# Weights prepared through PSUM, x loaded from a layout by block, and layer 0 run three blocks ahead

**Trace summary.** The page is one execution under the profiler, slowest core; times in us unless marked ns, Lnnn a source line. Parts: engine busy times, 40 slices in busy tenths (PEclk is TensorE's granted clock), DMA queues, the critical chain, the costliest instruction groups (busy, mean ns, idle before and its releaser), DMA issues.

```text
span 2753.7 us, 52170 instructions
## 1 busy us (share of the span) xinstructions
PE 2634.0 (96%) x17732; PEld 2615.0 (95%) x17732; DVE 1966.7 (71%) x2721; ACT 1519.2 (55%) x2261; POOL 2159.2 (78%) x1376
## 2 busy tenths in 40 slices
PE   0599999999999999999999999999999999999998
PEld 0589999999999999999999999999999999999996
DVE  3367777777777777777777777777687777777772
ACT  2355555555555555555555555555565555555552
POOL 6468888887888888877788888887787777787771
PEclk9899999999999999999999999999999999999999
DMA  4454444455444445445544444444554444444330
GB/s 127 113 134 128 117 125 128 117 127 129 127 125 125 123 118 127 126 114 129 137 119 126 125 119 123 125 127 116 131 135 114 128 121 121 120 123 127 100 108 22
DMA packets 420310, 332.34 MB, mean 121 GB/s; under 512 B 209462, under 2 KB 336630, under 8 KB 419939
## 3 DMA queue, kind: packets, MB, share of 16 engines
q1 hardware_dynamic: 415055, 326.44, 45.5%
q0 software_dynamic: 4992, 2.57, 0.7%
HBM read 306.96 MB, written 21.89 MB: 119 GB/s over the span
## 4 chain that ended last, share of the span: by engine, by line
PE 90%; POOL 3%; issue 3%; DMA 2%; DVE 1%; ACT 1%; SPq 0%; POOLq 0%; ACTq 0%; DVEq 0%
PE acc_C L755 28%; PE acc_A L755 27%; PE acc_C L757 13%; PE acc_A L757 12%; PE acc_B L755 6%; POOL z_low L445 3%; PE acc_B L757 3%; DMA x_shifted<-w_swapped 1%; DMA x_three_times<-x_transposed_dram 0%; DVE weights L596 0%; PE acc_B L782 0%; PE acc_C L777 0%; ACT z_high L479 0%; DMA x_repeated<-w 0%; PE x_spread L777 0%
## 5 line engine op out<-in xcount | busy, mean ns | idle before, releaser
L445 POOL TENSOR_TENSOR z_low<-z_full,z_high 128x768 fp32r<-128x768 f32 (+3 forms) x1216 | 2001.3, 1673 | 521.8 <-ACT z_high L479 515.0
L479 ACT ACTIVATE z_high<-z_full 128x768 fp32r<-128x768 f32 (+3 forms) x1216 | 937.2, 776 | 665.6 <-PE acc_A L757 219.7
L755 PE MATMUL acc_C<-weights,z_high 128*128 128x400 f32 (+1 forms) x3982 | 1177.0, 364 | 8.8 <-DVE z_low L662 4.8
L755 PE MATMUL acc_A<-weights,z_high 128*128 128x400 f32 x3968 | 1172.8, 363 | 10.8 <-POOL z_low L445 10.8
L757 PE MATMUL acc_C<-weights,z_low 128*128 128x200 f32 (+1 forms) x3982 | 1016.5, 255 | 0.0
L757 PE MATMUL acc_A<-weights,z_low 128*128 128x200 f32 x3968 | 1012.4, 255 | 0.0
L649 DVE TENSOR_TENSOR z_full<-x_spread,hidden_repeated 128x768 f32<-128x768 f32 x896 | 824.6, 948 | 244.1 <-issue 176.9
L757 PEld LDWEIGHTS acc_C<-weights,z_low 128*128 128x128 f32 (+1 forms) x3982 | 762.7, 192 | 0.0
L757 PEld LDWEIGHTS acc_A<-weights,z_low 128*128 128x128 f32 x3968 | 759.7, 191 | 0.0
L755 PEld LDWEIGHTS acc_A<-weights,z_high 128*128 128x128 f32 x3968 | 746.6, 188 | 13.7 <-issue 9.4
L755 PEld LDWEIGHTS acc_C<-weights,z_high 128*128 128x128 f32 (+1 forms) x3982 | 749.7, 188 | 10.1 <-issue 5.9
(11 more groups left out here) (57 smaller groups left out, 553.4 us busy)
## 6 DMA issues: line engine op xcount, KB each, us to landing
hidden_repeated<-hidden_dram_B SPq DMA_DIRECT2D x320, 240.0 KB
hidden_repeated<-hidden_dram_A SPq DMA_DIRECT2D x320, 240.0 KB
x_shifted<-x_transposed_dram SPq DMA_DIRECT2D x192, 273.0 KB
x_repeated<-x_transposed_dram SPq DMA_DIRECT2D x384, 120.0 KB
hidden_dram_B<-hidden_transposed SPq DMA_DIRECT2D x256, 32.0 KB
hidden_dram_A<-hidden_transposed SPq DMA_DIRECT2D x256, 32.0 KB
x_repeated<-x_transposed_dram SPq DMA_DIRECT2D x128, 60.0 KB
x_three_times<-x_transposed_dram SPq DMA_DIRECT2D x192, 39.0 KB
```

What stands on the lines that cost most here:

```text
L445: pool.tensor_tensor(zl[0:k, s, 0:n, :], full_of(*key)[0:k, 0:n, :], zh[0:k, s, 0:n, :].bitcast(f32), ALU.subtract).then_inc(low_pool, 1)
L479: act.activation(zh[0:k, s, 0:n, :], full_of(*key)[0:k, 0:n, :], ACT.Copy).then_inc(zh_done, 1)
L755: pe.matmul(acc[acc_of(kind, i)][:, e, 0:2 * UNITS], high, weights[0:k_high, w, :], start=(q == 0 and u == 0), stop=False)
```

**Old kernel.**

| what | value |
|---|---|
| time, median of 3 (lowest to highest) | 2755.43 us (2754.36 to 2759.95) |
| the profiled execution: its own time, its span | 2755.46 us, 2753.7 us |
| TensorE matmul, busy | 2634.0 us (96%) |
| GpSimd / VectorE / ScalarE, busy | 2159.2 us (78%) / 1966.7 us (71%) / 1519.2 us (55%) |
| the chain that ended last | TensorE 90%, GpSimd 3%, issue 3%, DMA 2%, VectorE 1% |
| mean granted TensorE clock | 0.993 of full speed |

**Computes.**

```python
e = stack([tbl_f[ids[:, f]] for f in range(39)], axis=1)       # x: (512, 39, 32)
hidden = x = e
for i in range(3):                                              # LAYER_SIZE = 200, 200, 200
    z = einsum('bmd,bnd->bmnd', x, hidden).reshape(B, -1, D)
    cur = relu(einsum('bcd,co->bod', z, Ws[i]) + bs[i][None, :, None])
    if i < 2:
        hidden, direct = cur[:, :100, :], cur[:, 100:, :]
    else:
        direct = hidden = cur
    finals.append(direct)
z = sum(concatenate(finals, axis=1), axis=-1)                   # (512, 400)
h = relu(concatenate([z, dense_ctx], axis=1) @ W_top1 + b_top1)
h = relu(h @ W_top2 + b_top2)
y = h @ W_top3                                                  # (512, 1)
```

**Modification.** It touches the preparation, the layout of x in DRAM, and the order of the first steps.

- The two packed arrays of layer 0's weights have 128 rows in place of 118. ScalarE copies each staged chunk of weights into PSUM, and VectorE subtracts from that copy; chunks have 5 tiles in place of 8, in 9 staging places in place of 4.
- `x_transposed_dram` is laid out by block, with 64 rows of fields (39, then the first 25 again). A block's shifted x comes in 1 transfer in place of 3, its threefold x in 1 in place of 3, its repeated x in 3 in place of 5.
- The fields are repeated by a ScalarE copy before the transposition. The 16 stores of the first turned x are issued half by SyncE and half by ScalarE.
- Layer 0 runs three blocks ahead. The first three blocks have x homes of their own (`x_shifted`, `hidden_repeated`, `x_repeated`); their loads are issued one behind the other, and their outputs are evacuated at places of their own.
- VectorE's large memsets and the transposition come behind the weights, as before; the memset of `pooled` joins them, and that of `x_repeated` is cut to small ones.

The diff, cut to its core:

```diff
-AHEAD = 2
+AHEAD = 3
...
-W_CHUNK = 8
+W_CHUNK = 5
...
+W0_PARTS = ((0, W_CHUNK), (W_CHUNK, T0))
...
+EARLY_EVAC = {("B", -3): (-2, QB), ("B", -2): (0, QB), ("B", -1): (0, QB + 2)}
+EARLY_USER = {("B", -1): ("B", -3), ("B", 0): ("B", -2), ("C", 1): ("B", 0)}
+EARLY_ACC = {("B", -3): "B", ("B", -2): "C", ("B", -1): "B", ("B", 0): "C"}
...
-        x2_dram = nc.dram_tensor("x_transposed_dram", [2 * F, BLOCKS, COLS], f32, kind="Internal").ap()
+        x2_dram = nc.dram_tensor("x_transposed_dram", [BLOCKS, FP, COLS], f32, kind="Internal").ap()
...
-        GW = W_CHUNK * UNITS
-        stage = [v.rearrange("p (t o) -> p t o", o=UNITS)
-                 for v in (zf_flat[:, 0:GW], zf_flat[:, GW:2 * GW], xb_flat[:, 0:GW], hr_flat[:, 0:GW])]
-        w0_stage = [v.rearrange("p (t o) -> p t o", o=UNITS)
-                    for v in (zf_flat[:, 2 * GW:2 * GW + T0 * UNITS], xs_flat[:, 0:T0 * UNITS])]
+        GW, W0W = W_CHUNK * UNITS, T0 * UNITS
+        pooled_flat = pooled[:, :, :].rearrange("p a c -> p (a c)")
+        homes = [(zf_flat, 2 * W0W), (xb_flat, 0), (xb_flat, GW), (hr_flat, 0), (hr_flat, GW), (xs_flat, 0),
+                 (pooled_flat, 0), (zf_flat, 0), (zf_flat, GW)]
+        stage = [v[:, at:at + GW].rearrange("p (t o) -> p t o", o=UNITS) for v, at in homes]
+        w0_stage = [zf_flat[:, n * W0W:(n + 1) * W0W].rearrange("p (t o) -> p t o", o=UNITS) for n in range(2)]
...
+        w_ps = [v[:, 0:GW].rearrange("p (t o) -> p t o", o=UNITS)
+                for v in [acc[k][:, :, :].rearrange("p e n -> p (e n)") for k in "ABC"] + [xps_flat]]
+        x_homes = {("B", -2): hr_flat, ("B", -1): xb_flat}
+        x_homes = {k: (v[:, 0:T0 * COLS].rearrange("p (t c) -> p t c", c=COLS), v[:, T0 * COLS:(T0 + 1) * COLS])
+                   for k, v in x_homes.items()}
...
+        def x_quarters(n, quarters):
+
+            views = []
+            for pb in quarters:
+                for fb in range(FP // 32):
+                    for e in range(DB):
+                        at = x2_dram[SUB_BLOCKS * n:SUB_BLOCKS * n + 1, 32 * fb:32 * fb + 1, e * P + 32 * pb:e * P + 32 * pb + 1]
+                        views.append((bass.AP(x2_dram.tensor, at.offset, [[COLS, 32], [FP * COLS, SUB_BLOCKS], [1, 32]]),
+                                      xt[32 * pb:32 * pb + 32, e:SUB_D:DB, fb, :]))
+            return views
...
-            sp.dma_start(w0_stage[0][0:K0 + 1, :, :], w0_direct).then_inc(w0_loaded, 16)
-            sp.dma_start(w0_stage[1][0:K0 + 1, :, :], w0_swapped).then_inc(w0_loaded, 16)
+            sp.dma_start(w0_stage[0], w0_direct).then_inc(w0_loaded, 16)
+            sp.dma_start(w0_stage[1], w0_swapped).then_inc(w0_loaded, 16)
             for n in range(W_CHUNKS):
-                if n >= 4:
-
-                    sp.wait_ge(w_high, 1 + n - 3)
-                    sp.wait_ge(w_low, 1 + n - 3)
                 t0, t1 = W_CHUNK * n, min(2 * LT, W_CHUNK * n + W_CHUNK)
-                sp.dma_start(stage[n % 4][:, 0:t1 - t0, :], w12[:, t0:t1, :]).then_inc(stage_loaded[n % 4], 16)
+                if n in (W0_FREES, W0_FREES + 1):
+
+                    sp.wait_ge(w_added, len(W0_PARTS))
+                if n >= len(stage):
+
+                    sp.wait_ge(w_high, 3 + n - len(stage))
+                    sp.wait_ge(w_staged, 3 + n - len(stage))
+                sp.dma_start(stage[n % len(stage)][:, 0:t1 - t0, :], w12[:, t0:t1, :]).then_inc(stage_loaded[n], 16)
...
             def store_x(n):
 
                 sp.wait_ge(x_turned, n + 1)
-                for pb in range(4):
-                    for fb, rows in ((0, 32), (1, F - 32)):
-                        for v in range(2):
-                            r = F * v + 32 * fb
-                            at = x2_dram[r:r + 1, SUB_BLOCKS * n:SUB_BLOCKS * n + 1, 32 * pb:32 * pb + 1].offset
-                            dst = bass.AP(x2_dram.tensor, at, [[BLOCKS * COLS, rows], [P, SUB_D], [1, 32]])
-                            sp.dma_start(dst, xt[32 * pb:32 * pb + rows, :, fb, :]).then_inc(x_stored, 16)
+                for dst, src in x_quarters(n, range(4) if n else range(2)):
+                    sp.dma_start(dst, src).then_inc(x_stored, 16)
 
             def load_shifted(i):
 
                 if not exists("B", i):
                     return
                 n = block_of("B", i)
+                shifted, three = x_homes.get(("B", i), (xs, a3))
                 sp.wait_ge(x_stored, 16 * X_STORES * (n // SUB_BLOCKS + 1))
-                if n == 0:
-                    sp.wait_ge(ones_ready, 1)
+                if i < 0:
+                    sp.wait_ge(ones_ready, 3)
                 else:
 
-                    sp.wait_ge(z_done, Z["B", i - 1, QB - 1])
-                for c in range(SPT):
-                    at = x2_dram[c:c + 1, n:n + 1, 0:1].offset
-                    src = bass.AP(x2_dram.tensor, at, [[BLOCKS * COLS, F], [SPT * BLOCKS * COLS, T0], [1, COLS]])
-                    sp.dma_start(xs[F * c:F * (c + 1), :, :], src).then_inc(xs_loaded, 16)
-                    sp.dma_start(a3[F * c:F * (c + 1), :], x2_dram[0:F, n, :]).then_inc(a3_loaded, 16)
+                    sp.wait_ge(z_done, Z["B", i - 1 if i else -AHEAD, QB - 1])
+                at = x2_dram[n:n + 1, 0:1, 0:1].offset
+                sp.dma_start(three[0:K0, :], bass.AP(x2_dram.tensor, at, [[COLS, F], [0, SPT], [1, COLS]])
+                             ).then_inc(a3_loaded[n % AHEAD], 16)
...
+                sp.dma_start(shifted[0:K0, :, :].rearrange("p t c -> p (t c)"), bass.AP(x2_dram.tensor, at, [[COLS, F], [T0 * COLS, SPT], [1, T0 * COLS]])
+                             ).then_inc(xs_loaded[n % AHEAD], 16)
...
-                row = BLOCKS * COLS
-                for j in range(J):
-                    src = bass.AP(x2_dram.tensor, x2_dram[j:j + 1, n:n + 1, 0:1].offset,
-                                  [[J * row, FULL // NC], [0, NC], [1, COLS]])
-                    sp.dma_start(xb[0:FULL, s, j, :], src).then_inc(xb_loaded[kind], 16)
-                last = x2_dram[F - J:F - J + 1, n:n + 1, 0:1].offset
-                sp.dma_start(xb[FULL:P, s, 0:J, :], bass.AP(x2_dram.tensor, last, [[0, P - FULL], [row, J], [1, COLS]])
+                    sp.wait_ge(ones_ready, 4)
+                rows = xb[:, s, 0:J, :].rearrange("p j c -> p (j c)")
+                x_block = x2_dram[n:n + 1, 0:1, 0:1]
+                sp.dma_start(rows[0:FULL, :], bass.AP(x2_dram.tensor, x_block.offset,
+                                                      [[J * COLS, FULL // NC], [0, NC], [1, J * COLS]])
                              ).then_inc(xb_loaded[kind], 16)
-                sp.dma_start(xb[0:EX, s, J, :], bass.AP(x2_dram.tensor, last, [[row, J], [0, 2 * G], [1, COLS]])
+                last = x_block.offset + (F - J) * COLS
+                sp.dma_start(rows[FULL:P, :], bass.AP(x2_dram.tensor, last, [[0, P - FULL], [1, J * COLS]])
+                             ).then_inc(xb_loaded[kind], 16)
+                sp.dma_start(xb[0:EX, s, J, :], bass.AP(x2_dram.tensor, last, [[COLS, J], [0, 2 * G], [1, COLS]])
...
-            load_shifted(-AHEAD)
-            sp.wait_ge(w_high, 1 + W_CHUNKS)
-            sp.wait_ge(w_low, 1 + W_CHUNKS)
+            for i in range(-AHEAD, 0):
+                load_shifted(i)
...
-            act.wait_ge(w_added, 1)
-            act.activation(weights[0:K0 + 1, 0:T0, 0:UNITS], w0_stage[0][0:K0 + 1, :, :], ACT.Copy).then_inc(w_high, 1)
+            act.wait_ge(w0_loaded, 32)
+            for n, (t0, t1) in enumerate(W0_PARTS):
+                act.activation(w_ps[n][:, 0:t1 - t0, :], w0_stage[1][:, t0:t1, :], ACT.Copy).then_inc(w_staged, 1)
+            for n, (t0, t1) in enumerate(W0_PARTS):
+                act.wait_ge(w_added, n + 1)
+                act.activation(weights[:, t0:t1, 0:UNITS], w_ps[n][:, 0:t1 - t0, :], ACT.Copy).then_inc(w_high, 1)
             for n in range(W_CHUNKS):
                 t0, t1 = W_CHUNK * n, min(2 * LT, W_CHUNK * n + W_CHUNK)
-                act.wait_ge(stage_loaded[n % 4], 16 * (1 + n // 4))
-                act.activation(weights[:, T0 + t0:T0 + t1, 0:UNITS], stage[n % 4][:, 0:t1 - t0, :],
-                               ACT.Copy).then_inc(w_high, 1)
+                act.wait_ge(stage_loaded[n], 16)
+                act.activation(weights[:, T0 + t0:T0 + t1, 0:UNITS], stage[n % len(stage)][:, 0:t1 - t0, :], ACT.Copy
+                               ).then_inc(w_high, 1)
+                if n >= 2:
+
+                    act.wait_ge(w_low, n - 1)
+                act.activation(w_ps[(n + 2) % 4][:, 0:t1 - t0, :], stage[n % len(stage)][:, 0:t1 - t0, :], ACT.Copy
+                               ).then_inc(w_staged, 1)
+
+            def double_fields(c):
+
+                act.wait_ge(gathered_early, 16 * EARLY * (c + 1))
+                act.activation(xg[:, F:FP, :], xg[:, 0:EARLY, :], ACT.Copy).then_inc(x_doubled, 1)
+
+            double_fields(0)
+            act.wait_ge(x_turned, 1)
```

(144 more changed lines are left out.)

1 line of the change is left out of this document (removed).

**Estimate beforehand.** The prediction took TensorE to set the time from about 170 us on, leaving the start to move. It summed 15 + 12 + 5 = 32 us off 2755 us, rounded up to 2724 us, range 2708 to 2739 us.

**Outcome.** Faster: a run takes 0.62% less time than it did.

The changed kernel takes 2740.39 us (median of 5, 2736.92 to 2743.33) against 2754.61 us before (median of 5, 2754.36 to 2759.95): 14.2 us less, a quotient of the medians of 0.9948. The ratio estimated from all the executions is 0.9938, with a 95% interval from 0.9927 to 0.9949, which is about 17 us less. The profiled execution's span is 2737.3 us against 2753.7 us, 16.4 us less.

What follows compares the result with a forecast made beforehand.

Steps and rivals of the forecast that it cites:

- the chain of the start: Before TensorE starts: layer 0 weights land, VectorE splits all weights, x is turned at 61.5 us; shortening this moves TensorE's start.
- what was to be won behind the start: After TensorE starts: minus 12 us at best from layer 0 waits, slower clock and an added block, 5 us from later loads.
- that third block: Early layer 0 work: one more block, about 4 us of matmuls, fits into idle TensorE time, within the minus 12 us.
- The steady part: From about 170 us to the end: TensorE sets the time, so fewer x transfers are worth nothing.
- The weights: In the preparation: weight rows padded to 128 land by about 12 us, and splitting ends near 42 us.
- The gathers: On GpSimd in the preparation: less disturbed by a VectorE that reads PSUM, they end near 47 us.
- The size of the start: TensorE starts near 67 us, minus 15 us: x turned 10 us earlier, stores 3 us less, loads 1 to 2 us.
- later loads: Behind TensorE's start: a further 5 us saved by loads that come later.
- own homes: Behind TensorE's start: three blocks of x arrive without waiting for each other, within the minus 12 us.
- The other side: In the preparation: 26 shorter ScalarE copies become its bottleneck and added blocks delay layer 1, about 2762 us; slower 0.03.

**Where the prediction was right, and where its sum was off.**

**Forecast and outcome.** The forecast was 2724 us, 31 us less, with a range up to 2739 us. The median of 2740.4 us lies 1.4 us above that range; the estimated ratio of 0.9938, on the 2755.4 us that the forecast started from, gives 2738.4 us, just inside it. The direction and the chain of the start came out as said; what was to be won behind the start did not.

**The main cause.** The kernel is 14.2 us faster mainly because TensorE starts 12.1 us sooner, at 70.0 us in place of 82.1 us. With the weights of layer 0 back at 118 rows alone it started at 84.0 us, and the gain was gone (2754.5 us). Everything but the third block of layer 0 ahead is worth about 25 us (2731.0 us with layer 0 two blocks ahead and all else changed, beside 2755.8 us for the kernel before); the third block ahead costs 8 to 9 us of them (2740.4 us). The forecast had that third block as a gain.

**The steady part.** It was said that TensorE sets the time from 170 us on and that fewer x transfers are worth nothing there. That held as far as TensorE's work goes: from 2000 to 2600 us TensorE is busy for all of 600 us, with 4099 matmuls before and 4097 after.

**The weights.** They were said to land by 12 us and to be split by 42 us; ScalarE starts on them at 7.5 us, and VectorE ends at 35.1 us. DMA throughput in forty slices of the first 40 us, of the kernel before and then of the changed kernel, shows why:

```profile
GB/s 0 26 65 45 42 60 61 67 67 66 64 54 72 106 320 268 254 265 315 346 312 214 269 236 222 246 118 65 61 69 60 63 61 67 69 60 58 68 58 56
```

```profile
GB/s 0 19 168 297 409 414 403 414 407 407 402 395 404 403 392 409 392 400 400 396 388 400 372 96 15 2 15 16 16 15 3 14 16 16 16 1 15 16 16 16
```

With 118 rows the transfers of layer 0's weights run at some 60 GB/s, from 3 to 12 us and again from 27 us on; with 128 rows they run at some 400. Of the 16 DMA engines' time a share of 0.20 was busy from 2 to 11 us in the kernel before, and all of it from 3 to 20 us in the changed one. The Trainium skill, "DMA: Bandwidth & Descriptors", section "Why a DMA increments its semaphore by 16 and not by 1", says that a transfer is spread over the largest number of engines, at most 16, that divides the slowest dimension of both its sides. By that rule 118 rows go over 2 engines and 128 over 16, and the trace agrees in the main: some 60 against 400 GB/s. No view here shows which engines worked. With 118 rows put back in the changed kernel the weights were split only from 36 to 62.6 us, TensorE started at 84.0 us, and the time was 2754.5 us: all of the gain was gone.

**The gathers.** It was said that a VectorE that reads PSUM disturbs GpSimd's gathers less. In the kernel before, beside VectorE's subtractions with both operands in SBUF (start us, us, engine, line, operation):

```profile
41.50 3.36 POOL L430 DMA_INDIRECT x_gathered<-tbl,idx  x1 [0.30 <-issue]
45.16 1.43 POOL L430 DMA_INDIRECT x_gathered<-tbl,idx  x1 [0.30 <-issue]
45.69 1.82 DVE L596 TENSOR_TENSOR weights<-x_repeated,weights 128x1600 fp32r<-128x1600 f32 x1
```

In the changed kernel all 39 gathers (duration in ns, least/median/most; first and last start, us):

```profile
L459 POOL DMA_INDIRECT x_gathered<-tbl,idx x39: 940/944/1091, 3.0 to 50.6; - x39
```

They are undisturbed now, and the last starts at 50.6 us in place of 59.0 us. With VectorE's operand put back into SBUF alone, 12 gathers took 1.54 to 1.83 us in place of 0.94 us, TensorE started at 77.5 us, and the time was 2745.4 us. The Trainium skill, "SBUF — State Buffer", section "Who interferes with whom", says that a VectorE instruction with two SBUF inputs contends with a GpSimd instruction that reads SBUF, and that one with a single SBUF input, outside the two-port modes, doesn't; the runs agree for these gathers, which read their indices from SBUF. For the turn of x the padding and the route through PSUM are worth their gain only together: without the first the weights are late (x turned at 67.2 us), without the second the gathers (60.3 us, where the kernel before had 61.5 us).

**The size of the start.** 15 us were forecast, 12.1 us were measured. x is turned at 53.0 us in place of 61.5 us, 8.5 us in place of 10: 39 undisturbed gathers at 0.94 us with 0.30 us between them end at 51.5 us, not at 47. From the end of the turn to the landing of the last store it took 5.0 us (54.1 to 59.0 us) in place of 7.4 (62.5 to 69.9), 2.5 us less against 3. The two loads, from the first issue to the landing (59.03 to 66.09 us, in place of 69.93 to 77.75), save 0.8 us against 1 to 2.

**What lies behind the start: the term that was mis-sized.** 17 us were forecast, 12 of them for x that arrives without waiting, a slower clock avoided and a third block in idle time, and 5, for which no row was given, for later loads. The profiled spans differ by 16.4 us (2753.7 and 2737.3 us), which leaves 16.4 - 12.1 = 4.3 us. TensorE's busy time fell by 8.0 us (2634.0 to 2626.0 us), as fewer of its matmuls ran slowly (31 of those with 400 columns took over 0.45 us in place of 59; most take 0.36 us; the mean granted clock rose from 0.993 to 0.996), but its idle time behind the start grew by 3.7 us (119.7 - 82.1 = 37.6 before; 111.3 - 70.0 = 41.3 after). Of the 11.4 us that TensorE waited for layer 0 behind the start, 8 us were to be taken back together with the slower clock; 8.4 us are left, and 10.3 us of another wait for the same layer came on top. Most of what was missed is in the third block ahead, which was to fit into idle time and did not:

- Its homes hold three blocks, and the fourth block, which the program puts ahead of the first of layer 1, has to load like any other. That load is issued at 84.8 us, though its buffer is free from 68.3 us, because SyncE stands at a store and a load in front of it. It lands at 91.4 us; VectorE's pooling, which frees the PSUM for that block, comes behind that block's products in VectorE's order, and TensorE waits 10.3 us for it.
- With that one load issued early the wait fell to 4.6 us and the time to 2733.6 us.
- With only two blocks ahead the wait isn't there: TensorE waits 17.2 us for layer 0 at other places, but its idle time behind the start is 35.5 us in place of 41.3 us. The first layer 1 block is multiplied out 9.8 us sooner (105.7 us in place of 115.5 us; in the kernel before it was 123.1 us), and the time is 2731.0 us. The price paid is one block's 28 matmuls, about 4.1 us at 0.146 us each, that are then done later.

VectorE's timeline of the changed kernel has another wait of the third block, which the early load left in place (3.52 us there):

```profile
105.39 0.45 DVE L761 STREAM_TRANSPOSE hidden_transposed<-hidden_taken_out 128x256 f32<-128x256 f32 x1 [3.51 <-DMA hidden_dram_B<-hidden_transposed]
```

Two blocks are evacuated one behind the other there through one buffer, and the second waits for the store of the first. That this is the 2.6 us between 2733.6 and 2731.0 us is argued, not shown: no run took it away, and the two intervals overlap.

**What the x homes bring.** The forecast had own homes as part of the gain. With two blocks ahead and no home for the second, the time was 2732.9 us against 2731.0 us, which is within the noise: the first layer 1 block waits for the first block's hidden rows and not for the second block's x, and it was multiplied out at 104.9 us without the home and at 105.7 us with it. The new preparation alone gave 2748.5 us, TensorE starting at 73.7 us; the remaining 17 us to 2731.0 us come from the stores and loads of x and what follows. Of them 4.2 us are the start (69.5 us), and in the two spans 6.8 us are busy time (2633.6 and 2626.8 us). How the rest divides between the layout and the fewer transfers stays open. The busy time isn't a firm gain either: with three blocks ahead and the weights at 118 rows it was 2634.0 us again.

**The other side.** 26 shorter ScalarE copies were named as what could make it slower. They end before 35 us, 18 us ahead of the turn of x, and cost nothing. It was also said that the blocks ahead could delay layer 1; that is what happened, at 8 to 9 us and not at all that was won.

**What to carry to other kernels.**

Ahead of a start that hangs on two chains (weights, gathers), read when each would be done alone: here, with either one left as it was, x was turned at 60.3 or 67.2 us, and both together brought it to 53.0 us. Before running a stage further ahead, follow the first block that does not fit into the extra buffers: in an in-order queue its load stands behind waits that have nothing to do with it, and in this kernel that cost more than the extra block's work. The throughput of a transfer with a row count like 118 is worth a look: here ten more rows of zeros were a condition of the whole gain.

**What the runs showed of the hardware that was not expected.**

- The transfer of 118 rows of 5,600 bytes ran at about 60 GB/s, that of 128 rows at about 400.
- A gather's issue on GpSimd took 0.94 us, and 1.54 to 1.83 us beside a VectorE subtraction of 1,000 elements per partition with both operands in SBUF; with one operand in PSUM it stayed at 0.94 us.
- TensorE's first matmul behind the wait of 10.28 us took 0.70 us, at a granted clock of 0.50 in the stretch from 95 to 100 us, the lower of the two levels (1.2 GHz), and the next ones with 400 columns took 0.58 us each; behind the wait of 2.11 us at 82.7 us it took 0.42 us, at a granted clock of 1.00 (2.4 GHz), and the next ones 0.36 us. The first ones of the kernel, from 70.0 to 74.5 us, took 0.58 us too, though the row from 70 to 75 us gives a granted clock of 1.00; why stays open.
